# A new instruction order in the first self-attention, a tiled router product, and LayerNorm statistics moved one stage earlier

## The diff under test

Six edits:

- On TensorE, the order within a step: the router's logits, then the weighing of the step before, then transposes and projections, with the place count at the end of the step before the one where it was.
- On VectorE: the normalising one step sooner, directly behind the maximum; the router's choice one step sooner; the place addition behind the maximum as before, but ahead of the normalising.
- On ScalarE: the copy of the router's turned rows ahead of the exponential.
- The router's logits: the router weights (padded with zeros to 32 columns) are now the stationary side, in four 32-column tiles of the array, and the rows are the moving side. VectorE transposes the result in blocks.
- The LayerNorm statistics of the self-attention (passes 0 to 6) are taken in the cross-attention before it, one row group per batch from batch 103 on, and kept in tiles of seven passes; those of the last pass are taken in step 1.
- The order on GpSimd follows; the router's weights are loaded after GpSimd has cleared their tile.

```diff
-CHUNK, ROUTE_STEPS = 16, 12
+CHUNK, ROUTE_STEPS = 16, 13
+READY = B - 25
@@ LayerNorm: held passes of mean, variance, root and shift
-        self.mv = t("mean_var", [P, GPS, 2])
+        self.mv = t("mean_var", [P, held * GPS, 2])
...
+    def own(self, i):
+        return slice(i % self.held * GPS, (i % self.held + 1) * GPS)
...
-        self.ln = LayerNorm(nc, None, s, "s0", X, consts, None, 0, on_act=True, tiles=small)
+        self.ln = LayerNorm(nc, None, s, "s0", X, consts, None, 0, on_act=True, tiles=small, held=SG - 1)
@@ CrossAttention.vector
-            if self.ready and n == SG and j in (5, 6):
-                dve.wait_ge(s.x_bias, tag, GPS - 1)
-                for half in range(GPS // 2):
-                    self.ready.ln.take_stats(dve, 0, (j - 5) * (GPS // 2) + half)
+            if self.ready and 0 <= i - READY < (SG - 1) * GPS:
+                group, of = divmod(i - READY, GPS)
+                dve.wait_ge(s.x_bias, tag, i - READY)
+                self.ready.ln.take_stats(dve, group, of)
@@ CrossAttention.gpsimd
+            if self.ready and 0 <= i - READY < (SG - 1) * GPS and (i - READY) % GPS == GPS - 1:
+                self.ready.ln.root(pool, (i - READY) // GPS)
@@ Router
-        self.router = sb("router", [P, KD, E])
+        self.router = sb("router", [P, KD, T])
+        self.turned = sb("turned", [P, P])
...
     def load(self, sp):
+        sp.wait_ge(self.s.v_zero, "s0")
...
     def logits(self, pe, i, banks):
...
-        for j in range(GPS):
-            for k in range(KD):
-                ins = pe.do.matmul(bank[:, j * E:(j + 1) * E], self.xT[i % 2][:, k, j * P:(j + 1) * P], self.router[:, k, :],
-                                   start=k == 0, stop=k == KD - 1)
+        for k in range(KD):
+            rows = self.xT[i % 2][:, k, :].rearrange("p (j r t) -> p r j t", j=GPS, t=T)
+            for r in range(P // T):
+                out = bank[r * T:(r + 1) * T, 0:GPS * T].rearrange("p (j t) -> p j t", t=T)
+                ins = pe.do.matmul(out, self.router[:, k, :], rows[:, r], start=k == 0, stop=k == KD - 1)
...
     def shift(self, dve, i, banks):
         s = self.s
-        logit = banks["logit", i][:, 0:GPS * E].rearrange("p (g e) -> p g e", e=E)
+        logit = self.turned[:, :].rearrange("p (g e) -> p g e", e=T)[:, :, 0:E]
         dve.wait_ge(s.logit_ps, i)
+        dve.do.transpose(self.turned[:, :], banks["logit", i][:, 0:GPS * T]).then_inc(*s.route.at(i, 0))
...
@@ SelfAndRouter.tensor
-            if j == 3 and routed is not None:
-                self.places.count(pe, routed, banks)
-            if g == G:
-                a.weigh(pe, G - 1)
+            if j == 1 and routed is not None:
+                router.logits(pe, routed, banks)
+            if 2 <= g <= G:
+                a.weigh(pe, g - 1)
             if j == 0 and routed is not None:
                 for k in range(KD):
                     router.turn(pe, routed, k, banks)
...
-            if j == 1 and routed is not None:
-                router.logits(pe, routed, banks)
             if j >= 1 and after is not None:
                 for m in range(KD):
                     a.project(pe, after, "qkv"[j - 1], m, banks)
-            if 1 <= g < G:
-                a.weigh(pe, g - 1)
-        self.places.count(pe, SG - 1, banks)
+            if g == 1:
+                a.weigh(pe, 0)
+            if j == 2 and routed is not None:
+                self.places.count(pe, routed, banks)
@@ SelfAndRouter.scalar
+            if j == 0 and routed is not None:
+                for k in range(KD):
+                    router.keep_turned(act, routed, k, banks)
             if now is not None:
                 a.exponent(act, g)
...
@@ SelfAndRouter.vector
-        for j in range(GPS):
-            a.ln.take_stats(dve, 1, j)
...
+            if g == 1:
+                for n in range(GPS):
+                    a.ln.take_stats(dve, SG - 1, n)
+            if j == 1 and routed is not None:
+                router.shift(dve, routed, banks)
             if j == 3 and routed is not None:
                 self.places.add(dve, routed, banks)
+            if 1 <= g <= G:
+                a.normalise(dve, g - 1)
+            if now is not None:
+                a.turn_prob(dve, g)
             if j == 1 and routed is not None:
-                router.shift(dve, routed, banks)
-            if j == 1 and after is not None and after + 1 < SG:
-                for n in range(GPS):
-                    a.ln.take_stats(dve, after + 1, n)
-            if j == 2 and g < G and rows is not None:
+                router.choose(dve, routed)
+            if rows is not None and (j == 2 and g < G or g == G):
                 take_rows(rows)
-            if j == 2 and routed is not None:
-                router.choose(dve, routed)
             if j == 3 and after is not None:
                 for m in range(KD):
                     a.turn_v(dve, after, m, banks)
-            if now is not None:
-                a.turn_prob(dve, g)
-            if 2 <= g <= G:
-                a.normalise(dve, g - 2)
-            if g == G:
-                a.normalise(dve, G - 1)
-                take_rows(rows)
```

More of the change, by code:

```diff
@@ L286, with __init__ @@
 class LayerNorm:
-    def __init__(self, nc, stack, s, tag, X, consts, dest, buffers=1, on_act=False, tiles=None):
-        self.s, self.tag, self.X, self.consts, self.dest = s, tag, X, consts, dest
+    def __init__(self, nc, stack, s, tag, X, consts, dest, buffers=1, on_act=False, tiles=None, held=1):
+        self.s, self.tag, self.X, self.consts, self.dest, self.held = s, tag, X, consts, dest, held
         self.c, self.on_act = s.norms[tag], on_act
@@ L293, in __init__ @@
         self.stats = t("stats", [P, GPS, 6])
-        self.mv = t("mean_var", [P, GPS, 2])
-        self.var = t("var", [P, GPS])
-        self.rstd = t("rstd", [P, GPS])
-        self.minus_mean, self.shift = (t("minus_mean", [P, GPS]), t("shift", [P, GPS])) if on_act else (None, None)
+        self.mv = t("mean_var", [P, held * GPS, 2])
+        self.var = t("var", [P, held * GPS])
+        self.rstd = self.var if held > 1 else t("rstd", [P, GPS])
+        self.minus_mean = t("minus_mean", [P, held * GPS]) if on_act else None
+        self.shift = (self.minus_mean if held > 1 else t("shift", [P, GPS])) if on_act else None
         self.xn = [t(f"xn{i}", [P, GPS, D]) for i in range(buffers)]
@@ L324, in root @@
             pool.wait_ge(c.mean, tag, i)
-            pool.do.tensor_tensor(self.shift[:, :], self.minus_mean[:, :], self.rstd[:, :], ALU.mult).then_inc(*c.shift.at(tag, i))
+            pool.do.tensor_tensor(self.shift[:, own], self.minus_mean[:, own], self.rstd[:, own], ALU.mult).then_inc(*c.shift.at(tag, i))
     def scale(self, dve, i):
-        c, tag = self.c, self.tag
+        c, tag, first = self.c, self.tag, self.own(i).start
         dve.wait_ge(c.rstd, tag, i)
@@ L332, in scale @@
         for j in range(GPS):
-            ins = dve.do.tensor_scalar(self.rows(i)[:, j, :], self.X[:, GPS * i + j, :], self.mv[:, j, 0:1],
-                                       self.rstd[:, j:j + 1], ALU.subtract, ALU.mult)
+            n = first + j
+            ins = dve.do.tensor_scalar(self.rows(i)[:, j, :], self.X[:, GPS * i + j, :], self.mv[:, n, 0:1],
+                                       self.rstd[:, n:n + 1], ALU.subtract, ALU.mult)
         ins.then_inc(*c.xn.at(tag, i))
     def scale_on_act(self, act, i, some=range(GPS)):
-        c, tag = self.c, self.tag
+        c, tag, first = self.c, self.tag, self.own(i).start
         act.wait_ge(c.shift, tag, i)
@@ L342, in scale_on_act @@
         for j in some:
-            ins = act.do.activation(self.rows(i)[:, j, :], self.X[:, GPS * i + j, :], ACT.Identity, bias=self.shift[:, j:j + 1],
-                                    scale=self.rstd[:, j:j + 1])
+            n = first + j
+            ins = act.do.activation(self.rows(i)[:, j, :], self.X[:, GPS * i + j, :], ACT.Identity, bias=self.shift[:, n:n + 1],
+                                    scale=self.rstd[:, n:n + 1])
         if some[-1] == GPS - 1:
@@ L446, in __init__ @@
         region = self.END - 2 * ctx * 4
-        self.s, self.mats, self.free = s, mats, region - 448
+        self.s, self.mats, self.free = s, mats, region - 576
         self.limit = self.free
@@ L1115, in gpsimd @@
                 self.ln.root(pool, 1 if i == 5 else n + 1)
-            if (self.opening or self.ready) and n == SG and j == 6:
-                (self.opening or self.ready).ln.root(pool, 0)
+            if self.opening and n == SG and j == 6:
+                self.opening.ln.root(pool, 0)
+            if self.ready and 0 <= i - READY < (SG - 1) * GPS and (i - READY) % GPS == GPS - 1:
+                self.ready.ln.root(pool, (i - READY) // GPS)
             if n == 1 and j < 4 and self.opening:
@@ L1407, in load @@
     def load(self, sp):
-        sp.do.dma_start(self.router[:, :, :], self.mats["router"]).then_inc(*self.s.w_in["moe", "router"].at(0))
```

(26 more changed lines are left out.)

57 lines of the change are left out of this document (29 added, 28 removed).

## The computation

```python
x = x + xattn0(layernorm(x), ctx)                      # cross-attention, stage x0
x = x + attn0(layernorm(x), w_Q, w_K, w_V)             # self-attention, 16 heads of 16, stage s0
x = x + ffn0(layernorm(x), router_w, w_gate, w_up, w_down)   # 8 experts, 2 chosen per row, stage moe
x = x + xattn1(layernorm(x), ctx)
x = x + attn1(layernorm(x), W_qkv, W_out)
x = x + bitlinear(layernorm(x), weight)

def attn0(x):                       # x: 128 x 32 x 256
    q, k, v = x @ w_Q, x @ w_K, x @ w_V          # split into 16 heads
    probs = softmax(q k^T / sqrt(16))
    return probs v                               # no output product

def router(x):                      # the first part of ffn0
    routing = softmax(x @ router_w.T)            # 8 values per row
    top_w, top_i = top_k(routing, 2)
    return top_w / sum(top_w), top_i
```

## The kernel as it stood

| what | before |
|---|---|
| median of three runs | 2576.3 us (2574.9 to 2583.25) |
| the profiled execution, its own time | 2582.0 us |
| the profiled execution, its span | 2580.1 us |
| TensorE busy | 2406.9 us (93%) |
| VectorE busy | 1812.8 us (70%) |
| ScalarE busy | 1253.8 us (49%) |
| GpSimd busy | 841.0 us (33%) |

### Its profile

How to read it: one execution, slowest core, us unless ns; L and a number is a source line. 1 busy time by engine, 2 the same in 40 slices (tenths; PEclk the granted TensorE clock), 3 DMA queues, 4 the chain that set the end, 5 groups by cost and what they waited for, 6 DMA issues and landing times. The chain is left out here.

```text
span 2580.1 us, 103373 instructions
## 1 busy us (share of the span) xinstructions
PE 2406.9 (93%) x44640; PEld 1981.7 (77%) x44640; DVE 1812.8 (70%) x3820; ACT 1253.8 (49%) x2826; POOL 841.0 (33%) x740
## 2 busy tenths in 40 slices
PE   7999999999988867999996999999997999999997
PEld 6888888888855545888885777777776888888885
DVE  6778777777756664222225888888886788888886
ACT  5666666666544423333334777777763223232332
POOL 3333333332222112433335444444221333333231
PEclk9999999999998867999998999999997999999998
DMA  6555555554323244111115888887772000000000
GB/s 204 147 147 158 157 156 151 156 156 125 101 58 101 77 162 178 48 52 46 49 43 167 237 232 235 234 236 224 221 203 86 3 3 3 11 11 11 11 11 26
DMA packets 199554, 298.98 MB, mean 116 GB/s; under 512 B 29368, under 2 KB 107324, under 8 KB 197824
## 3 DMA queue, kind: packets, MB, share of 16 engines
q1 hardware_dynamic: 192288, 275.58, 36.1%
q0 software_dynamic: 6816, 16.79, 2.0%
HBM read 170.75 MB, written 78.77 MB: 97 GB/s over the span
## 5 line engine op out<-in xcount | busy, mean ns | idle before, releaser
L839 ACT ACTIVATE prob_x<-ps_score_x,neg_max_x 128x257 f32<-128x257 f32 x1024 | 403.6, 480 | 203.4 <-DVE neg_max_x L907 203.4
L907 DVE TENSOR_REDUCE neg_max_x<-ps_score_x 128x2 f32<-128x514 f32 x512 | 329.0, 684 | 108.2 <-PE ps_score_x L723 107.0
L734 PEld LDWEIGHTS ps_v_x<-v_wide_x,probT_x 128*32 128x32 f32 x18432 | 288.4, 108 | 126.8 <-issue 121.4
L734 PE MATMUL ps_v_x<-v_wide_x,probT_x 128*32 128x68 f32 x18432 | 336.0, 223 | 25.0 <-issue 20.2
L931 DVE STREAM_TRANSPOSE probT_x<-prob_x 128x1152 f32<-128x1152 f32 x256 | 344.0, 1344 | 0.0
L1073 POOL TENSOR_TENSOR ctxT_x_lo<-ready,ctxT_x_hi 128x514 fp32r<-128x514 f32 x128 | 153.0, 1196 | 386.5 <-ACT ctxT_x_hi L818 304.9
L2439 POOL TENSOR_TENSOR rot_s<-turned_s,swapped_s 128x512 f32<-128x512 f32 x128 | 164.5, 1297 | 327.7 <-DVE swapped_s L2368 288.1
L1073 POOL TENSOR_TENSOR split<-loaded,split 128x514 fp32r<-128x514 f32 x128 | 153.7, 1201 | 326.8 <-ACT split L818 302.2
L230 PE MATMUL ps_x<-split,w_q_x_hi 128*128 128x258 f32 x1024 | 208.0, 300 | 10.3 <-POOL split L1073 8.6
L1979 DVE TENSOR_TENSOR hid_moe<-ps_up_moe,silu_moe 128x512 f32<-128x512 f32 x71 | 49.1, 692 | 202.9 <-PE ps_up_moe L230 202.9
L723 PE MATMUL ps_score_x<-kT_x,q_x 32*64 32x257 f32 x4096 | 177.7, 401 | 14.3 <-ACT prob_x L839 10.3
(11 more groups left out here) (296 smaller groups left out, 6010.0 us busy)
## 6 DMA issues: line engine op xcount, KB each, us to landing
v_wide_x<-v_x SPq DMA_DIRECT2D x512, 76.5 KB, 2.2
v_out_x<-v_x SPq DMA_DIRECT2D x128, 306.0 KB, 4.3
v_wide_x<-v_out_x SPq DMA_DIRECT2D x512, 76.5 KB, 3.1
ready<-ctx SPq DMA_DIRECT2D x128, 257.0 KB, 3.6
loaded<-ctx SPq DMA_DIRECT2D x128, 257.0 KB, 4.2
gate_whole<-moe_experts SPq DMA_DIRECT2D x32, 256.0 KB, 3.7
lo_out<-gate_whole SPq DMA_DIRECT2D x32, 256.0 KB
w_moe<-lo_out SPq DMA_DIRECT2D x8, 1024.0 KB, 8.3
```

The lines of the kernel that those rows point to most:

```text
L734: ins = pe.do.matmul(self.ps_v[r * T:(r + 1) * T, b % 2, :, :], self.probT[b % 3][:, r, n * T:(n + 1) * T], self.v_wide[b % 4][:, :, r, n, ...
L839: act.do.activation(self.prob[b % 3][:, r, 0:S], self.ps[:, r, 0:S], ACT.Exp, bias=self.neg_max[b % 2][:, r:r + 1]).then_inc(*s.exp.at(tag ...
L907: dve.do.tensor_reduce(self.neg_max[b % 2][:, r], self.ps[:, r, 0:S], AX_X, ALU.max, negate=True).then_inc(*s.neg_max.at(tag, b, half))
```

## Forecast, written ahead of the run

TensorE, busy 20.83 of 24.87 us, plus its waits was taken to bound a pass. Five passes 39 us less, last group and tail 7 less, statistics 2 more: 44 us less, 2532 us, range 2518 to 2552.

## Measured

The edit saved 1.0% of the run time.

| what | before | after |
|---|---|---|
| median of six runs each | 2580.8 us (2574.9 to 2585.3) | 2555.8 us (2552.1 to 2564.6) |
| ratio, with its 95% interval | | 0.9897 (0.9883 to 0.9912), 26.6 us less |
| the profiled execution, its span | 2580.1 us | 2551.1 us |
| TensorE busy | 2406.9 us | 2381.0 us |
| VectorE busy | 1812.8 us | 1817.8 us |

The forecast was 2532 us, 44 us less than the 2576.3 us known then, with a range of 2518 to 2552. The kernel became faster, but by 26.6 us, 1.0%, and not by 44. (The 26.6 us are the ratio applied to 2580.8 us; the two medians themselves differ by 25.0 us. The median of before over six runs is 4.5 us above that over the first three.)

What follows compares the result with a forecast made beforehand.

Steps and rivals of the forecast that it cites:

- Five full passes: In the self-attention with the router, five passes with all work fall from 140.5 to 101 us, 39 us less.
- 4.0 us of waits a pass: TensorE's waits in a self-attention pass, for banks and the router's choice; about 3.5 us of them would go.
- low stretches that stay: In the self-attention passes, low-clock stretches were expected to go; if they stayed, 10 us of the gain would be lost.
- The router's product: In each self-attention pass, the router's product falls from 1.95 us to an estimated 0.5 us.
- eight matmuls against sixteen weight loads: Reason for the router product's 0.5 us: eight matmuls of 128 columns replace sixteen weight loads.
- The last pass and the tail: At the self-attention's end, two low-clock products of 3.58 us become about 1 us each, one wait goes: 7 us less.
- each producer come ahead of its reader's other work: Within a self-attention pass, producers come before their readers' other work, removing about 3.5 of 4.0 us of waits.
- The statistics in the cross-attention: 28 statistics of about 0.55 us join the cross-attention, mostly fit into idle VectorE time, and cost 2 us.
- The base: The whole kernel's time before the change, 2576.3 us, from which the forecast took 44 us.
- The chance of 0.95 for faster: For the whole kernel: chance 0.95 of faster, against 0.03 for the same and 0.02 for slower.
- The strongest case for a slower kernel: Statistics delay each cross-attention batch's maximum, unsettle TensorE's order and clock; low clock stays: about 2590 us, slower's chance 0.02.

## Review

### Why the prediction was wrong in size and right in kind

The main cause of the measured 26.6 us (ratio 0.9897, 2580.8 us before) is that TensorE's waits for the router inside a pass went away, and most stretches at half clock with them: the five full passes fell from 140.5 to 103.0 us in the traces. Two edits of order did most of it. ScalarE copies the router's turned rows ahead of the exponential, and choice and place count come a step sooner; put alone into the kernel before, they took the five passes to 111.2 us and gave a ratio of 0.9894 (0.9874 to 0.9915), the same as the whole change within some 5 us. The forecast was 44 us. Point by point:

- **Five full passes, forecast 39 us less: right in size, with a reason that is half the story.** They fell by 37.5 us, to 20.6 us each against a forecast of 20.2. Of 4.0 us of waits a pass 3.7 went, as forecast; 0.9 us a pass came back as the new wait told below. With the copy first alone, a wait of 2.14 us became 0.34 us, worth 9 us in five passes, while these passes fell by 20.1 us; the other 11 us came from the clock, whose mean over the slow passes rose from 0.78 to 0.83 up to 0.93. So it was right that fewer gaps mean a higher clock, and this was worth more than that wait itself; the forecast's 10 us for low stretches that stay was too little (18.6 us by the estimate from the passes before). But hardly any gaps were not enough: with the two edits of order alone, and with the whole change but the old product, two of five passes still had a mean clock of 0.92, with TensorE busy all but 0.3 to 0.4 us. Their low stretches begin right behind the old product of sixteen matmuls with 8 columns. With the tiled product the whole change had none in these passes; with the fetches moved as well it had one, behind a wait of 1.8 us for v.
- **The router's product, forecast 0.5 us instead of 1.95: nearly right, but it pays otherwise than forecast.** It took 0.64 us. (The forecast's eight matmuls against sixteen weight loads compare unlike counts: the trace has sixteen matmuls and as many weight loads for either product.) Alone in the kernel before it gave 11.6 us, more than the 1.3 us per pass; its low-clock passes ran at 0.87 instead of 0.83. On top of the new order a pass at full clock fell by 0.4 us only, because the time went into the wait for v; two passes in five rose from 0.92 to full clock, which was worth 3.4 us.
- **The last pass and the tail, forecast 7 us less: this step failed.** From the start of the last pass, TensorE's last place count did come 5.0 us sooner, but the first expert tile only 0.7 us sooner. The forecast read the tail as a chain of TensorE and VectorE. In truth 16.3 MB of expert weights are fetched from the last weighing on, together with 2.1 MB of rows that are stored; TensorE waits for all of the weights before the first expert tile, and the gather for that tile takes 6.4 us beside them, against 3.2 us where part of them came earlier. From the first of these fetches to the first tile it is 47.7 us before and 47.45 us after, and 47.4 to 48.3 us in the variants that left the fetches alone. With three experts fetched after the last scores instead, the first tile came 5.0 us sooner in the kernel after and 0.7 us sooner in the kernel before. So the DMA held back 4.3 us of the change's gain.
- **Not in the sum: a new wait, and this failed too.** The forecast let each producer come ahead of its reader's other work; with the weighing ahead of the projections that does not hold for v. TensorE reaches the weighing in the second step of a pass before the DMA has placed v: 9.1 us of waits over the attention. The second pass rose from 18.73 to 21.58 us with a stretch of lower clock, and the first two together by 3.6 us. With the weighing between the two halves of the q projection the second pass took 18.70 us, each full pass 20.22 us, and the passes together 4.8 us less.
- **The statistics in the cross-attention, forecast to cost 2 us: right to about a microsecond.** In the whole change they cost 0.8 us. Moved alone they changed nothing in time (ratio 1.0004, 0.9991 to 1.0018); they fit between the work of VectorE, save about 1 us where the cross-attention runs out. They also gained nothing alone, since TensorE bound the pass. They begin to matter when TensorE's pass is 19.8 us: with the statistics left in the attention, passes were 22.2 us or more, and the one pass without them 20.2 us.
- **The base.** The forecast started from 2576.3 us, the median of three runs; over six it was 2580.8 us. Those 4.5 us are more than the 3.8 us by which the result lies above the range. The difference in time, 26.6 us instead of 44, is wrong for the reasons above. The chance of 0.95 for faster was right in direction, for the interval lies below 1; the forecast's 1.7% and the measured 1.0% are both gains of under 2%.

In the traces, the forecast's 44 less 1.5 for the passes, 6.3 for the tail and 3.6 for the new wait, plus 1.2 for the cheaper cross-attention, gives 33.8 us. That is no more than the table of stretches added up, from the first scores of the cross-attention to the first expert tile. The way to 26.6 us is in stretches that no edit touched: the profiled execution of after started 2.2 us later and lost 2.7 us behind the first expert tile, and the traces together show 29.0 us where the many runs show 26.6. These 7 us are not settled; single traces of one kernel differ by as much there.

The strongest case for a slower kernel, that the statistics would delay each maximum of the cross-attention and unsettle the clock, did not happen: its first to last scores took 691.85 us against 691.65.

### What to carry to other kernels

Where engines share a small ring of banks, look for the reader that empties a bank behind unrelated work, and put that copy first: one such move was worth 18.6 us here, about half of it by the clock of TensorE. Before pricing a shorter tail, find what the next stage waits for: if DMA that starts at a fixed event ends last, the gain of the engines waits beside it (47.4 to 48.3 us from the first fetch to the first tile, whatever the engines did). Here an earlier start of part of that DMA paid, up to the point where the engines' own chain ended last again, 28.3 us after the last place count. When an instruction is moved ahead, list all that it waits for, a DMA among it, and look whether another piece of work of equal length can stand before it.

### What the runs showed of the hardware

- The clock paid more than the wait that went. With the copied rows' wait cut from 2.14 to 0.34 us, no pass had a mean clock below 0.93, where three of five had been at 0.78 to 0.83, and the five passes fell by 20.1 us for 9 us of waits; with the other wait cut and this one kept, two passes were still at 0.81. The Trainium skill, TensorE: Matmul & The Clock Gate, Part 1, says that the clock is halved by default and released by activity. The traces agree as far as they show both levels: 1.00 (2.4 GHz) in passes with hardly a gap, and 0.50 (1.2 GHz) in the tail, where TensorE is busy 8.34 of 33.09 us.
- The clock also fell where TensorE did not wait. In the kernels with the copy first and the old product, all ten low stretches inside the five passes begin right behind that product, 1.95 us of matmuls with 8 columns each, with at most 0.3 us of waiting between; a projection that follows takes 5.4 us instead of 3.7. In the four kernels with the tiled product and the new order, the five passes ran at full clock, save one with a low stretch behind a wait of 1.8 us. That the old product is the cause rests on one pair of traces, the whole change with either product: two low stretches against none.
- A small copy on VectorE took 3.54 us instead of 0.17. After the change, GpSimd's clearing of the wide v (two instructions) starts before VectorE's conversion to bf16; before, it started 1.25 us after. The rows of the kernel after:

```profile
736.96 7.53 POOL L1698 MEMSET v_wide_s<- 128x4352 f32 x2
```
```profile
737.23 3.54 DVE L1529 CAST ones_placed<-constants 128x128 bf16<-128x128 f32 x1
```

The conversion began 0.27 us behind the first clearing and ended at 740.77 us, about when that did (740.7 us, if the two clearings share their 7.53 us equally). It costs nothing here, since VectorE has 6 us to spare before the first scores. The Trainium skill, SBUF — State Buffer, the section on the two separate sides, says that GpSimd and a VectorE instruction that uses both port pairs, as a conversion can, take a shared pair of ports as an exclusive lock, and that whoever comes second is blocked for the whole instruction. This row agrees; which mode the conversion ran in, no run shows.
